# Layer 0 attention with one score bank for each lane, the head lane in its own bank, bias rows turned on TensorE, and another order

## The chip, the cores and the metric

The kernel runs on the 8 cores of one Trainium2 chip. Every core runs the same program on two of the 16 batches, and no core talks to another. The metric is the device time of the slowest core, in microseconds. Before the change it is 304.02 us (median of 3 runs, 302.63 to 304.19).

## The reference

A decoder of four layers, each with three residual steps, on x of shape (16, 128, 128) with a context of the same shape:

```
x = x + L0_attn(ln(x))      # 16 heads of 8, rotary positions, causal softmax
x = x + L0_xattn(ln(x))     # retention: a decay matrix times the squared context
x = x + L0_ffn(ln(x))       # 128 -> 512, butterfly products of 9 stages, gelu, 9 stages, 512 -> 128
x = x + L1_attn(ln(x))      # a filter from a fractal dimension of ln(x)'s first rows, and a code correction
x = x + L1_xattn, L1_ffn    # masked attention; 8 linear experts, 2 chosen
x = x + L2_attn, L2_xattn, L2_ffn   # relative positions; relu attention; attention plus 8 experts
x = x + L3_attn, L3_xattn, L3_ffn   # geodesic attention (arccos kernel); one-head attention; 8 experts with 512 hidden
```

The fractal dimension is taken over the first 1024 normed values of the whole x after layer 0, which are 8 tokens of batch 0. So every core needs those 8 tokens through layer 0.

## The kernel before

**Lanes.** A core has three lanes. Lanes 0 and 1 are its own two batches of 128 tokens. Lane 2, the head lane, carries the 8 tokens of batch 0 through layer 0 only. Then `fractal` (on all four compute engines) turns its x into the matrix `circ`, which both own lanes need for `filtered`, the third step of `filter_and_code` in layer 1.

**Chains.** Beside the lanes run two chains that multiply the butterfly factors together, seven stages each. `up_stages` makes each stage in two halves (L1744) in the banks `aside` and bank 2 of `core`, and ScalarE copies each half back (L1965). VectorE then applies the last two factors (`up_cross`, L1557 to L1865), TensorE turns the result and ScalarE writes `w_upT`. `down_stages` makes one stage of four products in bank 3 and VectorE copies it back (L1878). Its start waits for `down_cross` on GpSimd. The stage matrices come from HBM in six DMAs.

**Banks.** PSUM has eight banks: `own0`, `own1`, `own2` (also the bank for keys of both lanes), the four of `core`, and `aside`. An attention puts the scores of its four groups of four heads into the four banks of `core`. The order is: four masks (L459), four products of 32 contracted rows (L479) one after another, on VectorE for each group a maximum (L913) and a subtraction (L914) into `pT`, four transposes for each group back into the same bank (L488), an exponential for each group on ScalarE (L1273), and the products with the values (L508) into the lane's own bank. So one lane at a time has the banks. `holder` makes TensorE wait until a bank's last reader is done. The head lane goes the same way with 8 of 128 columns.

**Bias rows.** The bias vectors come as rows in a DMA of 336 KB. VectorE splits them into three bfloat16 parts over 96 partitions in five operations (L1850, L1853), and `add_row` adds one with a product of ones.

**Order.** Each engine's instructions are one stream. The strings in `ORDER` say, step by step, which lane or helper puts its next step into the stream, so a step that waits holds up all that stands behind it. In the string of TensorE 8 and 9 are filler products (`warm_up`, L1772, and `keep_warm`, L1779), 18 and 58 of them. The order of SP's loads stands in the code: x, first pack, wide, context, stages 0 and 7, biases, mask, other stages, rel, later weights.

**Layers 1 to 3.** In the old order lane 1 leads and lane 0 follows. Lane 1's attention of layer 0 comes first, and lane 0's masks are put in only after lane 1's retention step. The geodesic attention of layer 3 (`geodesic_attention`) has the cosines (L500) in the four banks of `core`, then logarithms, tangents and exponentials over 128x2048 values on ScalarE (L1345 to L1373) between two table loads (L110), and then the products with the values. The last step is `mlp_mixture`, with 128 products of L650 and as many of L662 in both lanes together.

Of the kernel before, what the change touches and what calls it, by code (L numbers as in the profile page):

```python
# [17 lines left out]
HEADS = 16  # L18
# [23 lines left out]
STAGES_OF = {0: 1, INNER_STAGES: 1, 1: 2, INNER_STAGES + 1: 2, 3: 4, INNER_STAGES + 3: 4}  # L42
# [16 lines left out]
        "01233233124420150111101000101100011011001001100",  # L59
    "sync":  # L60
        "11110200010",
    "tensor":
        "888888888888888828182122222322202223333431343343233433451242242121132101197171217211127171716771"
        "760000101090101016000010191010910991901191101110991901010111110100910109990119110190100000990919"
        "100100000111111109909090000001111199111101111190199900000000111991910101000110111000000010101110"
        "110101011100000001011191900901109909001000100900090900999999109191919110110111111111999010111001"
        "01111101101000010901900001000000001000000000",
    "vector":
        "110022122222222012222185588585456456422543222121121121212124080277117771171717117117717770707070"
        "701107010711710011100101101000001111101011000110011010100110111110111111111111010010000011110000"  # L70
        "000000000000000000000110111110111100111001111111100000100101111111000000111111110100000010111110"
        "100101011011110101101110100101010101000100110110010001000000000011111111111100010101010010111000"
        "011001111111101101010101000001001001001000101000000000000100000000000110010",
    "scalar":
        "213222232303333333333322311151512251551545554114100100101010110010101101001110100111001100111000"
        "011111011000000011111101000010011110111010100001000101010010001101100101011101010110111101110110"
        "00000000000010000",
# [48 lines left out]
def decoder_program(nc, dram, cols, out):  # L126

    with ExitStack() as whole:
# [18 lines left out]
        biases_in, mask_in = sem("biases_in"), sem("mask_in")  # L147
# [70 lines left out]
        bias_bf = sb("bias_bf", [96, cols["biases"]["bias_rows"][1]], BF16)  # L218
        ones_bf = sb("ones_bf", [96, 128], BF16)
# [32 lines left out]
        def bias_rows(name):  # L252
            a, n = cols["rows_of"][name]
            return bias_bf[:, a:a + n]
# [108 lines left out]
        def half_bank(half):  # L363
            return (aside, bank(2))[half]
# [1862 lines left out]
```

## Time and profile before

| what | us |
|---|---|
| median of three runs | 304.02 |
| the profiled execution | 302.52 |
| its span on the slowest core (core 7) | 300.5 |
| spans of the eight cores | 293.1 to 300.5 |
| TensorE busy | 238.1 (79%) |
| VectorE busy | 164.9 (55%) |
| ScalarE busy | 121.7 (40%) |
| GpSimd busy | 37.9 (13%) |
| mean granted TensorE clock, core 7 | 0.863 |

The span is from the first to the last instruction, and the 2.0 us between it and the time lie around it. A line of the profile names the engine, the line of the kernel, what is written and read, and how often. Where TensorE's instructions overlap in its pipeline, the distance between two starts says more than the duration. A float32 product is two instructions, so x8 is four products.

### The profile page before, as it was taken

The page shows a single profiled execution, that of the slowest core. Times are in us where ns is not written, and L with a number is a line of the kernel's source. Part 1 is how long each engine was busy: PE and PEld are TensorE (multiplying, and loading weights), DVE is VectorE, ACT ScalarE, POOL GpSimd, SP SyncE. Part 2 cuts the span into 40 slices and gives each one's busy share as a digit, 9 for nine tenths or more (in the row PEclk, how much of TensorE's full clock was granted, in tenths as well). Part 3 has the DMA queues.
Part 4 walks back from the last instruction along what each step waited for, and adds up shares of the span by engine and source line. Part 5 has one row for each costly group of instructions (what it writes and reads, how often), then busy time and mean ns, then how long its engine had stood idle before and what let it go on. Part 6 is the DMA issues. An engine that isn't in the chain of part 4 may idle for free.

```text
span 300.5 us, 4425 instructions; the slowest of 8 cores (293.1 to 300.5 us)
## 1 busy us (share of the span) xinstructions
PE 238.1 (79%) x1672; PEld 150.2 (50%) x1672; DVE 164.9 (55%) x504; ACT 121.7 (40%) x261; POOL 37.9 (13%) x74
## 2 busy tenths in 40 slices
PE   8699799888788896969797579678449726996796
PEld 2489556464364382337245346324114315694696
DVE  2526994774375955473538647847835661632222
ACT  1143046892271161025023233133992299433231
POOL 5560023111121010003002200200000000001000
PEclk9869999999799999699579957967955765999799
DMA  6999970000000007500830000000000000000000
GB/s 141 272 352 338 354 258 4 0 0 2 0 0 3 0 2 256 93 0 10 278 68 1 0 2 1 0 2 0 0 0 1 2 0 0 0 2 0 0 2 17
DMA packets 7670, 18.50 MB, mean 62 GB/s; under 512 B 497, under 2 KB 5633, under 8 KB 7009
## 3 DMA queue, kind: packets, MB, share of 16 engines
q1 hardware_dynamic: 7650, 18.23, 20.0%
q8 instruction: 13, 0.21, 0.3%
q14 instruction: 7, 0.06, 0.1%
HBM read 14.95 MB, written 3.28 MB: 61 GB/s over the span
## 4 chain that ended last, share of the span: by engine, by line
PE 48%; DVE 20%; ACT 15%; DMA 7%; issue 6%; SPq 2%; POOL 2%; POOLq 0%; DVEq 0%; ACTq 0%
PE own L650 5%; DVE pT L914 5%; DVE hs L913 4%; PE own L508 4%; PE core L662 4%; PE core L479 4%; DMA stages<-in_stages 4%; PE core L488 3%; PE core L469 3%; PE core L1824 3%; PE core L1744 3%; ACT L110 2%; DVE x_all L1011 2%; DMA sx<-shift 2%; PE core L451 2%
## 5 line engine op out<-in xcount | busy, mean ns | idle before, releaser
L913 DVE TENSOR_REDUCE hs<-core 128x4 f32<-128x512 f32 (+1 forms) x44 | 27.9, 634 | 23.6 <-PE core L479 23.6
L1507 POOL TENSOR_TENSOR rs<-mv,minus_half 128x1 f32<-128x1 f32 (+1 forms) x27 | 14.7, 548 | 181.5 <-DVE mv L853 181.5
L488 PE MATMUL core<-first,pT 128*128 128x128 f32 x160 | 28.3, 307 | 11.5 <-DVE pT L914 11.3
L1273 ACT ACTIVATE sx<-core 128x512 f32<-128x512 f32 (+1 forms) x44 | 24.1, 561 | 31.5 <-PE core L488 30.8
L488 PEld LDWEIGHTS core<-first,pT 128*128 128x128 f32 x160 | 19.2, 153 | 23.8 <-DVE pT L914 21.9
L914 DVE TENSOR_TENSOR pT<-core,hs 128x512 f32<-128x512 f32 (+1 forms) x44 | 28.2, 640 | 0.9
L508 PE MATMUL own<-sx,v 128*32 128x128 f32 (+1 forms) x416 | 23.8, 295 | 2.3 <-DVE v L1084 2.2
L1779 PE MATMUL aside<-warm 128*128 128x512 bf16 x58 | 22.4, 444 | 0.0
L508 PEld LDWEIGHTS own<-sx,v 128*32 128x32 f32 (+1 forms) x416 | 15.8, 119 | 12.1 <-issue 6.0
L650 PE MATMUL own<-xnT,later 128*128 128x128 f32 x128 | 20.4, 314 | 0.5 <-DVE gate L980 0.5
L390 PE MATMUL own<-first,xn 128*128 128x128 f32 (+1 forms) x24 | 8.1, 337 | 15.9 <-DVE xn L859 14.7
L650 PEld LDWEIGHTS own<-xnT,later 128*128 128x128 f32 x128 | 18.5, 225 | 1.2 <-DVE gate L980 0.7
L1011 DVE SCALAR_TENSOR_TENSOR x_all<-core,gate,x_all 128x128 f32<-128x128 f32 x32 | 11.0, 348 | 12.6 <-PE core L662 12.1
L1232 ACT COPY xnT<-own 128x128 f32<-128x128 f32 (+1 forms) x24 | 6.1, 256 | 28.3 <-PE own L390 28.3
L479 PE MATMUL core<-kX,qk 32*128 32x512 f32 (+1 forms) x88 | 15.4, 779 | 2.6 <-ACT qk L1251 1.5
L859 DVE TENSOR_SCALAR xn<-x_all,mv,rs 128x128 f32<-128x128 f32 (+2 forms) x27 | 10.2, 378 | 12.6 <-POOL rs L1507 12.5
L110 ACT ACT_TABLE_LOAD x13 | 16.7, 1283 | 0.9 <-PEq L2213 0.7
L1513 POOL TENSOR_TENSOR kX<-qk,first 128x512 f32<-128x512 f32 x10 | 10.5, 1051 | 51.0 <-ACT qk L1244 48.9
L390 PEld LDWEIGHTS own<-first,xn 128*128 128x128 f32 (+1 forms) x24 | 3.6, 149 | 22.6 <-DVE xn L859 17.0
L1779 PEld LDWEIGHTS aside<-warm 128*128 128x128 bf16 x58 | 6.3, 116 | 9.2 <-issue 8.6
L1278 ACT COPY sx<-own 128x256 f32<-128x256 f32 (+1 forms) x13 | 4.7, 360 | 15.0 <-PE own L508 15.0
L469 PE MATMUL core<-sx,first 128*128 128x512 f32 x16 | 10.4, 782 | 0.3 <-DMA sx<-shift 0.3
(265 smaller groups left out, 432.1 us busy)
## 6 DMA issues: line engine op xcount, KB each, us to landing
later<-in_later SPq DMA_DIRECT2D x1, 2404.5 KB, 22.3
later<-in_later SPq DMA_DIRECT2D x1, 2244.0 KB, 29.4
stages<-in_stages SPq DMA_DIRECT2D x2, 1024.0 KB, 14.6
later<-in_later SPq DMA_DIRECT2D x1, 2048.0 KB, 33.7
sx<-shift SPq DMA_DIRECT2D x8, 256.0 KB, 5.5
shift<-sx SPq DMA_DIRECT2D x2, 768.0 KB, 3.7
shift<-pT SPq DMA_DIRECT2D x2, 768.0 KB, 4.1
stages<-in_stages SPq DMA_DIRECT2D x2, 512.0 KB, 11.4
```

Source lines behind the costliest of these rows:

```text
L110: self.act.preload_act_table_set(name)
L469: nc.tensor.matmul(bank(g), ident, dshift[u][:, g * 512:g * 512 + 512], start=True, stop=False)
L479: nc.tensor.matmul(by_head(bank(g)[0:n, 0:PER_GROUP * n], PER_GROUP), qk[u][rows, 0:n], masked_keys(u)[rows], start=first, stop=True).then ...
L488: last = nc.tensor.transpose(out, rows, ident)
L508: last = nc.tensor.matmul(own[u][rows:rows + 32, t * 128:t * 128 + n], v32[u][0:n, pair, 2 * b:2 * b + 2, :], sx[u][0:n, h * 128:h * 128 + ...
L650: last = nc.tensor.matmul(plane(out, c), field("L3_ffn_W1")[:, a:a + 128], xnT[u][:, :], start=True, stop=True)
L913: yield from self.after(nc.vector.tensor_reduce(m, s, AX, ALU.max))
L914: nc.vector.tensor_tensor(group_heads(summed[u], g, n), s, per_head(m, n), ALU.subtract)\
L1011: return nc.vector.scalar_tensor_tensor(out=self.x[u], in0=y, scalar=gate[u][:, e:e + 1], in1=self.x[u], op0=ALU.mult, op1=ALU.add)
L1273: nc.scalar.activation(group_heads(sx[u], g, n), group_heads(core, g, n), ACT.Exp, scale=HSCALE)\
L1507: nc.gpsimd.tensor_tensor(rs[u][0:n, 1:2], mv[u][0:n, 1:2], minus_half[0:n, :], ALU.pow).then_inc(rstd_ready[u], 1)
L1779: nc.tensor.matmul(aside[:, :], warm[:, 0:128], warm[:, :], start=True, stop=True)
```

## The change

- **Own lanes in layer 0** (`lane_attention`, `narrow_attention`). Lane u has the one bank u of `core` for its scores: mask and product of group g together (`narrow_scores`), then VectorE's two operations, then the next group in the same bank. The transposes go to the lane's own bank (`narrow_transposed`), and ScalarE's exponential reads it there. Both lanes can be at their attention at the same time. Layers 1 to 3 keep the four banks.
- **Head lane.** All its results are in `own2`. One product with all 128 rows contracted makes the scores of 16 heads, against keys spread to 16 heads with the new field `head_of`. There is one maximum, one subtraction, 16 small transposes and one exponential, where there were four groups. VectorE takes its values (`head_keys_values`).
- **Chains.** The up chain has `aside` and bank 3, the down chain bank 2. The down chain's seven copies move from VectorE to ScalarE (`down_copies`).
- **Bias rows.** The 336 KB load is gone. The vectors are 8 columns in the first pack. GpSimd splits them in five small operations, TensorE turns one 128x128 tile, and VectorE writes all seven rows with one 128x896 operation out of bank 2.
- **Loads.** The stages come in eight DMAs of one or two, all ahead of the context. The mask follows the context.
- **Order.** All the strings are new. Fillers are 28 and 99. Lane 0 leads now.

```diff
+            def narrow_scores(self, u, g, taken):
+                self.holder.take(u, shift_ready[u], taken + g + 1)
+                nc.tensor.matmul(by_head(bank(u), PER_GROUP), ident_bf[:, :], over_four(causal_bf, SEQ), start=True, stop=False)
+                nc.tensor.matmul(by_head(bank(u), PER_GROUP), qk[u][group_rows(g), 0:SEQ], masked_keys(u)[group_rows(g)],
+                                 start=False, stop=True).then_inc(scores_psum[u], 1)
+            def narrow_transposed(self, u, g):
+                self.wait(shift_ready[u])
+                if g == 0:
+                    self.wait(v_ready[u])
+                else:
+                    self.wait(probs_ready[u])
+                for k in range(PER_GROUP):
+                    at = g * 512 + k * 128
+                    last = nc.tensor.transpose(plane(own[u], k), summed[u][:, at:at + 128], ident)
+                last.then_inc(shifted_psum[u], 1)
+            def narrow_attention(self, u):
+                taken = self.seen.count.get(shift_ready[u].num, 0)
+                self.wait(expanded[u])
+                for g in range(GROUPS):
+                    yield self.narrow_scores(u, g, taken)
+                    if g == 0:
+                        yield self.rope_values(u, SEQ)
+                    else:
+                        yield self.narrow_transposed(u, g - 1)
+                yield self.narrow_transposed(u, GROUPS - 1)
+                for g in range(GROUPS):
+                    yield self.narrow_values(u, g)
+                yield self.values_transpose(u)
+            def head_scores(self, u, n):
+                self.wait(expanded[u])
+                out = by_head(own[u][0:n, 256:256 + HEADS * n], HEADS)
+                nc.tensor.matmul(out, ident_bf[:, 0:n], causal_bf[:, None, 0:n].to_broadcast([SEQ, HEADS, n]),
+                                 start=True, stop=False)
+                nc.tensor.matmul(out, qk[u][:, 0:n], by_head(kX[u][:, :], HEADS), start=False, stop=True)\
+                    .then_inc(scores_psum[u], 1)
+                def bias_transpose():
+                    pe.wait_ge(bias_split, 4)
+                    t.holder.take(2, bias_parts, 1)
+                    nc.tensor.transpose(bank(2)[:, 0:128], bias_parted[:, :], ident).then_inc(bias_turned, 1)
+                    yield
-                load_tokens(ctx_all, "ctx", ctx_loaded)
                 for i, n in STAGES_OF.items():
                     sp.dma_start(stage_matrices(i, n), dram["stages"][:, i * HIDDEN0:(i + n) * HIDDEN0])\
                         .then_inc(stage_in[i], 16)
-                    if i == INNER_STAGES:
-                        sp.dma_start(bias_rest[:, :], dram["biases"]).then_inc(biases_in, 16)
-                        sp.dma_start(mask_raw[:, :], dram["mask"]).then_inc(mask_in, 16)
+                load_tokens(ctx_all, "ctx", ctx_loaded)
+                sp.dma_start(mask_raw[:, :], dram["mask"]).then_inc(mask_in, 16)
-                        nc.vector.tensor_copy(w_down[:, :], bank(3)).then_inc(down_taken, 1)
+                        nc.scalar.copy(w_down[:, :], bank(2)).then_inc(down_taken, 1)
```

The new order, read off the strings (a letter is one step of its lane). TensorE after the fillers: first steps of all three lanes, the head's scores, up stage 0, lane 0's first scores, the bias transpose, then up stages, lane 0's and lane 1's groups and the head's steps by turns. The first down stage stands behind lane 0's second group of transposes. The last down stage, the head's last product (`butterfly_out`) and lane 0's butterfly follow, with lane 1's last groups between them. In layer 1 lane 0 goes into its scores when lane 1 starts its filter. Further on the lanes' attentions take turns, and lane 1's whole layer 2 stands ahead of lane 0's cosines. Lane 1's cosines come 8 fillers and three small steps behind lane 0's, and its experts of layer 3 start inside lane 0's. GpSimd: both lanes' first key spreading comes behind the first half cross product, and the squares of the context stand ahead of the second cross product.

## Rows read from the trace of the kernel before

**Rows 1.** The page: its head, and busy time by engine.
```profile
span 300.5 us, 4425 instructions; the slowest of 8 cores (293.1 to 300.5 us)
PE 238.1 (79%) x1672; PEld 150.2 (50%) x1672; DVE 164.9 (55%) x504; ACT 121.7 (40%) x261; POOL 37.9 (13%) x74
```
**Rows 2.** Busy time by stretch: length, busy us by engine (instructions), granted clock, DMA share, GB/s.
```profile
18.00:37.00 19.00, 16.93 (x141) 14.70 (x141) 12.48 (x22) 5.45 (x17) 1.69 (x2) 0.94 1.01 345
...
190.00:228.00 38.00, 24.15 (x118) 10.32 (x117) 25.26 (x76) 21.33 (x35) 2.68 (x4) 0.74 0.00 1
228.00:258.00 30.00, 18.55 (x91) 10.80 (x91) 14.75 (x55) 19.97 (x34) 1.09 (x2) 0.65 0.00 1
```
**Rows 3.** TensorE in order of time: start us, duration us, what, idle before.
```profile
1.32 6.22 PE L1772 MATMUL aside<-warm 128*128 128x512 bf16 x16 [1.32 <-POOL warm L1589]
...
22.66 1.06 PE L1744 MATMUL core<-w_down,stages 128*128 128x128 f32 x8
23.55 0.61 PE L1744 MATMUL core<-w_up,stages 128*128 128x129 f32 x4
...
37.27 1.14 PE L479 MATMUL core<-kX,qk 32*128 32x512 f32 x8
```
**Rows 4.** The chain of waits in order of time: start us, us, what.
```profile
57.40 1.04 PE core L459 x4
...
154.06 0.86 PE core L469 x2
```
**Rows 5.** VectorE in order of time.
```profile
16.11 1.45 DVE L1850 CAST bias_bf<-bias_rest 96x896 bf16<-96x896 f32 x1 [1.44 <-DMA bias_rest<-in_biases]
...
38.43 0.69 DVE L913 TENSOR_REDUCE hs<-core 128x4 f32<-128x512 f32 x1 [0.26 <-PE core L479]
39.41 0.67 DVE L914 TENSOR_TENSOR pT<-core,hs 128x512 f32<-128x512 f32 x1
...
49.77 0.28 DVE L947 TENSOR_TENSOR x_all<-x_all,own 8x128 f32<-8x128 f32 x1 [3.39 <-PE own L398]
...
68.40 0.28 DVE L1947 COPY circ<-core 128x128 f32<-128x128 f32 x1
```
**Rows 6.** GpSimd in order of time.
```profile
17.15 1.53 POOL L1641 TENSOR_TENSOR wide_in<-down_mine,down_others 128x512 f32<-128x512 f32 x1
18.65 1.04 POOL L1513 TENSOR_TENSOR kX<-qk,first 128x512 f32<-128x512 f32 x1
```
**Rows 7.** TensorE in order of time: marks of the two lanes in layers 1 to 3.
```profile
69.35 0.49 PE L591 MATMUL own<-xnT,circ 128*128 128x128 f32 x2
...
79.71 2.09 PE L479 MATMUL core<-kX,qk 32*128 32x512 f32 x8
...
90.90 0.46 PE L591 MATMUL own<-xnT,circ 128*128 128x128 f32 x2 [0.23 <-ACT xnT L1232]
...
208.01 1.14 PE L500 MATMUL core<-kX,qk 32*128 32x512 f32 x8
...
237.15 1.88 PE L500 MATMUL core<-kX,qk 32*128 32x512 f32 x8
...
278.60 0.33 PE L390 MATMUL own<-first,xn 128*128 128x128 f32 x1 [1.10 <-DVE xn L859]
```
**Rows 8.** ScalarE in order of time, the two geodesic attentions.
```profile
210.49 1.15 ACT L1345 ACTIVATE pT<-sx,first 128x1024 f32<-128x1024 f32 x1 [0.29 <-DVE sx L1063]
...
223.80 2.17 ACT L1373 ACTIVATE sx<-sx 128x512 f32<-128x512 f32 x4
...
254.43 2.17 ACT L1373 ACTIVATE sx<-sx 128x512 f32<-128x512 f32 x4
```
**Rows 9.** TensorE and VectorE in order of time, the last experts.
```profile
291.63 1.06 PE L662 MATMUL core<-later,pT 128*128 128x128 f32 x8
292.52 1.06 PE L650 MATMUL own<-xnT,later 128*128 128x128 f32 x8
...
298.15 0.35 DVE L1011 SCALAR_TENSOR_TENSOR x_all<-core,gate,x_all 128x128 f32<-128x128 f32 x1 [0.53 <-PE core L662]
```

More of the change, by code:

```diff
@@ L252, in bias_rows @@
         def bias_rows(name):
[L253 to L254 removed]
+            at = list(BIAS_ROWS).index(name) * DIM
+            return bias_bf[:, at:at + DIM]
         def per_head(t, inner=SEQ):
@@ L363, in half_bank @@
         def half_bank(half):
-            return (aside, bank(2))[half]
+            return (aside, bank(3))[half]
         def half_columns(half):
@@ new lines, in head_turned, with head_attention @@
+            def head_turned(self, u, n):
+                self.wait(oT_ready[u])
+                for t in range(2):
+                    last = nc.tensor.matmul(own[u][0:n, t * 128:t * 128 + 128], oT[u][:, t * n:t * n + n], ident,
+                                            start=True, stop=True)
+                last.then_inc(o_psum[u], 1)
+            def head_attention(self, u, n):
+                yield self.head_project(u, n)
+                yield self.head_scores(u, n)
+                yield self.head_transposed(u, n)
+                yield self.head_values(u, n)
+                yield self.head_turned(u, n)
@@ L1121, in rope_attention @@
                 yield from self.rope(u, n)
-                yield from self.attention(u, n)
+                if u == HEAD_LANE:
+                    yield from self.head_keys_values(u, n)
+                    yield from self.head_shift(u, n)
+                else:
+                    self.seen.next(k_ready[u])
+                    self.seen.next(expanded[u])
+                    for g in range(GROUPS):
+                        yield from self.shift_scores(u, g, bank(u))
                 yield from self.normalise(u, n)
@@ L2072, in shifted_sines, with bias_parts_of_rows @@
     return np.concatenate([table[SEQ - 1:], np.zeros((1, DIM)), table[:SEQ - 1]]).T
-def stacked(rows):
-    out = np.zeros((96, rows.shape[1]), np.float32)
-    for i in range(3):
-        out[32 * i:32 * i + rows.shape[0]] = rows
-    return out
+def bias_parts_of_rows():
+    parts, at = np.zeros((128, len(BIAS_ROWS)), np.float32), 0
+    for row, names in enumerate(BIAS_ROWS.values()):
+        for _ in names:
+            parts[[at + part * BIAS_COLUMNS for part in range(3)], row] = 1.0
+            at += 1
+    return parts
 def lay_out(w):
```

234 lines of the change are left out of this document (150 added, 84 removed).

## The prediction

> **What bounds the kernel now.** I read the page first. No engine is full: TensorE is busy 79% of the span, VectorE 55%, ScalarE 40% [rows 1]. The chain of waits is spread over more than 650 pieces on all engines, so no single engine or line sets the end. What sets it is how two long dependent lanes fit into each other. So I went to the instructions in order of time and marked where each lane stands. The leading lane (1) reaches its filter, the first product with `circ`, at 69.35 us, its first layer 1 scores at 79.71 and its cosines at 208.01. The following lane (0) reaches its filter at 90.90 and its cosines at 237.15, and its last step at 278.60 [rows 7]. The last instruction that matters ends at 298.50 [rows 9]. The follower sets the end. It starts 21.6 us behind because its layer 0 attention cannot have the banks before the leader is done with them. Two things gate the leader: the banks (its scores come at 37.27, behind both chains) [rows 3] and `circ`, which is ready at 68.68, 18.6 us after the head lane's last addition at 50.05 [rows 5].
>
> **Layer 0: TensorE's sum.** In the new order everything up to the head lane's last product is one queue, so I add it up. Prices are distances between starts. A down stage takes 0.89, so an up half (half the columns) 0.45 [rows 3]. A 512-column float32 product takes 0.86 and a mask 0.26 (1.04 for four) [rows 4]. Four group products issued one after another take 1.07 to 1.14 altogether, not four times 0.86 [rows 3, 4]: they sit in four different sets of 32 rows and overlap. Alone in its bank a group overlaps nothing, so I price mask and product at 1.1. This is what one bank costs: 8 groups x 0.86 = 6.9 against 2 x 1.1 = 2.2, so 4.7 us more of TensorE in layer 0 (from below 0, if the engine overlaps other work; from above 4.7). I take 4.7. The head lane's single product gives back under 1 us.
>
> The Trainium skill speaks of this place: in "TensorEngine Tiling (Array Packing)", under Theoretical Speedup and Key Properties, small contractions run up to four at a time in separate row tiles, while a change of the tiling mode drains the engine. The 1.14 for four agrees with its factor. Its drain would come on top at each of the eight lone groups, and no row here shows it; by the page the change trades away just this speedup, and the sum above has it in.
>
> The items ahead of the head lane's last product: head lane 6.0, leader's whole attention 9.4 (4 groups 4.4, transposes 1.8, values 1.3, the rest 1.9), follower up to its third transposes 6.8, up chain 14 x 0.45 + 0.4 = 6.7, down chain 7 x 0.89 = 6.2, bias transpose 0.1. Together 35.2. The ten extra fillers run at the price of about 0.2 once warm (16 took 6.22, most of it cold [rows 3]), so the queue opens at 10.8 rather than 8.7, and the product ends at 46.0. I add 2 for stalls: 48. The stalls I can name: the bias transpose needs GpSimd's fourth small piece, which stands behind the key spreading and a cross product (1.53 and 1.04 [rows 6]), so it comes near 18; and the down chain. Its start needs the second cross product, now behind the context's landing: at 345 GB/s [rows 2], with 5.2 MB ahead of it, the context lands near 21, and the cross product ends at 26, where it ended at 18.7 [rows 6]. TensorE comes to the first down stage at 26.7, so that is just hidden. If it came 3 us later, all 3 would be lost.
>
> VectorE has room: it drops 1.45 and four more operations for the bias rows and seven copies, and gets one 128x896 operation of 1.0 to 1.45. A group costs it 0.64 + 0.64 [rows 5], and the cycle of one bank (product 1.1, two operations 1.3) is 2.4 us. The lanes alternate in it. ScalarE gets the seven copies of the down chain, each of 512 columns like a group's operation (I take 0.6); they lie beside TensorE's other steps.
>
> So the head lane gains only about 2 us. What it gains more is behind it: the 18.6 us to `circ` were shared with an attention of 8 VectorE operations of 0.64 = 5.1 and its exponentials. In the new order only the leader's and follower's last small steps stand between them, so I take 13. `circ` is ready at 61, 7.5 us earlier. The leader's first layer 1 scores come at 79.71 - 7.2 = **72.5**. The follower's filter stands about 11 steps behind the leader's and comes near 73, 18 us earlier.
>
> **Layers 1 and 2.** The code here is as before. From the first layer 1 scores to the leader's cosines the old order takes 208.01 - 79.71 = 128.3 us [rows 7]. Now lane 1's layer 2 must be all done ahead of lane 0's cosines, where before about 8 us of it came after. Against that the follower starts 11 us closer. From below: I walked the eight attentions slot by slot on the banks (8.5 to 11 us from one lane's scores to the other's), which gives 119. From above: 11 more than now, 139, if no slot closes up. I take 128.3, as the two effects are of one size. Cosines at 72.5 + 128.3 = **200.8**.
>
> **Layer 3.** ScalarE's geodesic work begins 2.5 us after the cosines and ends 17.9 us after them (208.01 to 223.80 + 2.1 [rows 7, 8]). The two lanes' ends, 225.9 and 256.5, are 30.6 us apart now, though the work is only 15.4 of ScalarE (210.49 to 225.9). TensorE's clock is 0.65 to 0.74 there [rows 2], so this is latency. With both cosines issued close together ScalarE runs one after the other: 17.9 + 15.4 + 2 for the steps between = 35.3 after the first cosines, so the second ends at 236.1. Before it was 48.5 after the first. From there to the last instruction was 298.50 - 256.5 = 42.0. Now: values, output and the one-head attention 16 (as the follower does them alone), then 24 products of 0.9 (16 own and 8 left of the leader's; 291.63 to 292.52 is one [rows 9]) = 21.5 and 1.5 at the end: 39. I add 2 for each of two places where an order made beforehand waits. Last instruction at 236.1 + 39 + 4 = 279.1. The span has 2.0 more for the store, and the profiled execution 2.0 more around it: 283.1 against its 302.52. The median shown is 1.5 above that execution; I give half of it, rounded down on account of the walk: **283**.
>
> **The rivals.**
> - *Everything closes up.* The bank slots give 119 and the stalls of 4 do not come: 283 - 9 - 4 = 270. For it: VectorE at 55% and the 30.6 us gap. Against: orders made beforehand seldom run as laid out.
> - *Only the shift.* The leader's 7 us arrive, but lanes closer together need as much more time in layers 1 and 2 as they save in layer 3 (139 rather than 128). 283 + 11 = 294. For it: eight attentions of two lanes share four banks; the distance of the lanes now lets one lane's transfers and experts lie beside the other's attention.
> - *Layer 0 does not get faster.* GpSimd's late cross product holds the down chain; TensorE stands at the first down stage, and the head lane's last product slips past 57. Then `circ` comes at 70, both lanes are gated as before, and with the follower's 10 us in hand it ends at 283 + 9 = 292, or with the dense middle at 303. For it: only 0.7 us between the cross product's end and its use.
> - *Slower.* One mechanism: the shared score banks in the lockstep. If a slot costs 14 us rather than 8.5 to 11, since each lane's masks and scores wait for the other's last exponentials, the eight slots push the leader's cosines out. The price is about 3 us for each of seven slots on the 128: cosines at 222. The point is there: cosines after 220 give an end after 298.5 and a time past 302.5. With 225, 308. For it: the new order puts one lane's scores right behind the other's fourth transposes in every stage. Against: now they already do so at 147 to 198 us, at 9 to 20 us a slot.
>
> **How the numbers follow.** My forecast, 283 (own range 276 to 289), has 0.42. Everything closes up (270, below 276) has 0.22. Only the shift (294), with the first part of the late layer 0, has 0.25. The case near no change (303), has 0.03, and slower 0.08. Within 0.5% (302.5 to 305.5) is about what a measurement of this kernel can tell from no change. So faster 0.89, same 0.03, slower 0.08. The range 269 to 298 leaves out some 0.07 below and 0.13 above.
>
> **What would show it.** Right: the filter product at about 62 in one lane and 73 in the other; TensorE over 90% busy from 11 to 48 us; lone groups 1.1 us apart at least; cosines near 201 and, a few us later, in the other lane; the two geodesic runs on ScalarE back to back, 33 us in all; last expert near 279. Wrong: the down chain's first stage waiting for GpSimd; the head lane's last addition after 52; slots on the score banks of over 11 us; a gap on ScalarE between the two geodesic runs; or the follower's experts starting over 24 us ahead of the end.

## The result, and the profile after

The changed kernel takes 289.43 us (median of four runs, 286.39 to 290.18). The kernel before takes 303.4 us on the same chip. The ratio is 0.950, with a 95% interval of 0.938 to 0.962. The forecast was 283, with a range of 269 to 298. So sign and range held, and the time was 6.4 us above the forecast. The profiled execution took 289.1 us, and its eight spans run from 274.8 to 286.5. Ratios leave out executions in which the cores of one die fell behind at a lower clock, and of run 2 below this leaves only one (289.32 us) and so no ratio.

Here is the page of the changed kernel for core 1, whose span is 0.2 us short of the longest (head, busy time by engine, granted clock in 40 slices, chain by engine), to be held against [rows 1]:

```profile
span 286.3 us, 4511 instructions; the slowest of 8 cores (274.8 to 286.5 us)
PE 240.6 (84%) x1715; PEld 149.8 (52%) x1715; DVE 156.8 (55%) x488; ACT 124.2 (43%) x264; POOL 38.2 (13%) x80
PEclk9999999996589999955997999979965768999999
PE 47%; DVE 24%; ACT 14%; DMA 5%; issue 3%; SPq 3%; POOL 2%; DVEq 0%
```

TensorE does as much as before (240.6 against 238.1 us) in a span that is 14 us shorter. VectorE has 8 us less. The gain is idle time taken out, not work. Each slice of the row of the clock is 7.2 us. Its first dip (6, 5, 8) is from 64 to 86 us, and most of what follows is about it. Two more are at 122 to 136 us and at 208 to 243. The cores differ in them:

```profile
core 0: 274.8 us, clock 0.938
...
core 4: 286.5 us, clock 0.905
```

The marks of the lanes on core 4, the slowest, are in the table of TensorE in order of time (start, duration, line, operands, idle before). They answer to [rows 3, 7]:

```profile
1.32 8.05 PE L1923 MATMUL aside<-warm 128*128 128x512 bf16 x28 [1.32 <-POOL warm L1720]
...
18.57 0.39 PE L715 MATMUL core<-causal_bf,ident_bf 128*128 128x512 bf16 x1
18.89 1.12 PE L716 MATMUL core<-kX,qk 32*128 32x512 f32 x2
19.94 0.39 PE L715 MATMUL core<-causal_bf,ident_bf 128*128 128x512 bf16 x1
...
27.64 1.16 PE L1895 MATMUL core<-wide_in,stages 128*128 128x128 f32 x8 [1.11 <-POOL wide_in L1773]
...
49.08 1.04 PE L590 MATMUL own<-w_down,pT 128*8 128x128 f32 x8
...
64.53 0.46 PE L598 MATMUL own<-xnT,circ 128*128 128x128 f32 x2 [0.45 <-ACT xnT L1351]
...
66.62 2.04 PE L582 MATMUL own<-xnT,w_upT 128*128 128x128 f32 x8
...
80.01 2.09 PE L486 MATMUL core<-kX,qk 32*128 32x512 f32 x8
...
82.95 0.77 PE L598 MATMUL own<-xnT,circ 128*128 128x128 f32 x2 [0.45 <-ACT xnT L1351]
...
205.34 1.14 PE L507 MATMUL core<-kX,qk 32*128 32x512 f32 x8 [0.41 <-DVE kX L1006]
...
220.33 2.09 PE L507 MATMUL core<-kX,qk 32*128 32x512 f32 x8 [2.44 <-DVE kX L1006]
```

The lanes are 18.4 us apart at the filter (64.53 and 82.95) and 15.0 at the cosines, where they were 21.6 and 29.1 [rows 7]. The same product of eight instructions takes 2.04 us at 66.62, where the head lane's took 1.04 at 49.08. On core 0 that stretch looks different:

```profile
63.86 0.46 PE L598 MATMUL own<-xnT,circ 128*128 128x128 f32 x2 [0.45 <-ACT xnT L1351]
...
65.96 1.13 PE L582 MATMUL own<-xnT,w_upT 128*128 128x128 f32 x8
...
74.09 1.14 PE L486 MATMUL core<-kX,qk 32*128 32x512 f32 x8
```

From filter to layer 1 scores core 0 needs 10.2 us (63.86 to 74.09), core 4 15.5 (64.53 to 80.01), and core 7 of the kernel before 10.4 (69.35 to 79.71 [rows 7]; 9.7 to 11.0 on its eight cores). Busy time by stretch shows the reason. The columns are those of [rows 2], the last three being granted clock, DMA share and GB/s:

```profile
core 4 of [0, 1, 2, 3, 4, 5, 6, 7], span 286.5 us
...
52.00:66.00 14.00, 11.12 (x83) 7.06 (x83) 10.71 (x55) 10.12 (x21) 2.71 (x5) 1.00 0.00 1
66.00:88.00 22.00, 20.53 (x70) 10.98 (x68) 7.39 (x21) 7.73 (x18) 2.10 (x3) 0.51 0.00 1
...
core 0 of [0, 1, 2, 3, 4, 5, 6, 7], span 274.8 us
...
66.00:88.00 22.00, 19.81 (x131) 11.69 (x132) 10.71 (x31) 11.95 (x27) 2.64 (x4) 1.00 0.01 1
```

Core 4's TensorE is at 1.2 GHz nearly all the way from 66 to 88 us, and does 70 instructions where core 0 does 131 at 2.4 GHz.

Where the gain lies shows best in the medians over the eight cores of the two profiled executions. The leader's first layer 1 scores come 4.2 us earlier (79.6 to 75.4), its cosines 7.0 (207.3 to 200.3), and the last instruction 14.6 (294.7 to 280.1). So up to layer 1 it is about 4 us, in layers 1 and 2 about 3, and behind the leader's cosines about 8.

### The profile page after: what moved, and what is told of

Same layout as the page of the kernel before. It is cut to its first block, busy times and chain, and to the rows that moved or that the text cites. A ratio compares the mean times of both kernels' runs of the same rounds, so it can differ in the third digit from the quotient of the medians.

```text
span 286.3 us, 4511 instructions; the slowest of 8 cores (274.8 to 286.5 us)
## 1 busy us (share of the span) xinstructions
PE 240.6 (84%) x1715; PEld 149.8 (52%) x1715; DVE 156.8 (55%) x488; ACT 124.2 (43%) x264; POOL 38.2 (13%) x80
## 4 chain that ended last, share of the span: by engine, by line
PE 47%; DVE 24%; ACT 14%; DMA 5%; issue 3%; SPq 3%; POOL 2%; DVEq 0%
DVE pT L1026 6%; DVE hs L1025 6%; PE own L657 5%; DMA ctx_all<-in_head_ctx 5%; PE core L669 5%; PE core L476 3%; DVE x_all L1123 3%; PE core L486 3%; PE core L1895 3%; PE core L458 3%; ACT L114 2%; PE aside L1930 2%; PE core L495 2%; PE core L1981 2%; PE own L515 2%
## 5 line engine op out<-in xcount | busy, mean ns | idle before, releaser
L1025 DVE TENSOR_REDUCE hs<-core 128x4 f32<-128x512 f32 x40 | 27.2, 680 | 27.0 <-PE core L486 19.7
L1930 PE MATMUL aside<-warm 128*128 128x512 bf16 x99 | 32.6, 432 | 0.0
L1026 DVE TENSOR_TENSOR pT<-core,hs 128x512 f32<-128x512 f32 x40 | 27.3, 683 | 0.7
L495 PE MATMUL core<-first,pT 128*128 128x128 f32 x128 | 21.2, 290 | 7.0 <-DVE pT L1026 6.7
L1392 ACT ACTIVATE sx<-core 128x512 f32<-128x512 f32 x32 | 18.9, 598 | 15.2 <-PE core L495 14.9
L515 PE MATMUL own<-sx,v 128*32 128x128 f32 x384 | 21.2, 289 | 4.4 <-DVE v L1196 4.4
L495 PEld LDWEIGHTS core<-first,pT 128*128 128x128 f32 x128 | 14.1, 145 | 17.3 <-DVE pT L1026 16.4
L515 PEld LDWEIGHTS own<-sx,v 128*32 128x32 f32 x384 | 14.2, 113 | 10.6 <-DVE v L1196 6.4
L1645 POOL TENSOR_TENSOR kX<-qk,first 128x512 f32<-128x512 f32 x10 | 10.4, 1039 | 44.0 <-ACT qk L1363 41.0
L657 PEld LDWEIGHTS own<-xnT,later 128*128 128x128 f32 x128 | 15.5, 192 | 0.6 <-DVE gate L1092 0.3
L959 DVE TENSOR_SCALAR xn<-x_all,mv,rs 128x128 f32<-128x128 f32 (+2 forms) x27 | 9.7, 363 | 10.4 <-POOL rs L1639 10.2
L486 PE MATMUL core<-kX,qk 32*128 32x512 f32 x64 | 10.1, 701 | 0.7 <-ACT qk L1370 0.7
L1397 ACT COPY sx<-own 128x256 f32<-128x256 f32 (+1 forms) x13 | 4.6, 357 | 13.6 <-PE own L515 12.9
L1981 PE MATMUL core<-later,lift 128*128 128x512 f32 (+1 forms) x18 | 10.1, 653 | 0.3 <-DVE fractal_tile L2067 0.3
## 6 DMA issues: line engine op xcount, KB each, us to landing
later<-in_later SPq DMA_DIRECT2D x1, 2048.0 KB, 29.1
```

Of the source, the lines that this page charges most:

```text
L486: nc.tensor.matmul(by_head(bank(g)[0:n, 0:PER_GROUP * n], PER_GROUP), qk[u][rows, 0:n], masked_keys(u)[rows], start=first, stop=True).then ...
L495: last = nc.tensor.transpose(out, rows, ident)
L515: last = nc.tensor.matmul(own[u][rows:rows + 32, t * 128:t * 128 + n], v32[u][0:n, pair, 2 * b:2 * b + 2, :], sx[u][0:n, h * 128:h * 128 + ...
L657: last = nc.tensor.matmul(plane(out, c), field("L3_ffn_W1")[:, a:a + 128], xnT[u][:, :], start=True, stop=True)
L1025: yield from self.after(nc.vector.tensor_reduce(m, s, AX, ALU.max))
L1026: nc.vector.tensor_tensor(group_heads(summed[u], g, SEQ), s, per_head(m, SEQ), ALU.subtract)\
```

## The experiments

The times of a kernel before that stand beside a run are from the same chip and hour. Experiments 1 to 4, 5 to 8 and 9 to 12 ran side by side.

**1. The changed kernel again**, with no edit.

> The changed kernel once more, as the yardstick for the runs on this chip. Every theory: 286 to 290 us, ratio 0.95 to the kernel before. If the slowest core is set by where its clock is halved, the spans of the eight cores lie 8 to 12 us apart again, and the longest belongs to a core with a long halved stretch between the leader's filter and the follower's, or late in the span.

Measured: 287.01 us (284.18 to 290.40), kernel before 304.46. Its profiled execution has spans of 277.0 to 284.0. The result repeats. The spread between cores that run one program is 7.0 us here, short of the 8 to 12 that were expected; the slowest core (0) needs 10.8 us from filter to scores, so its lag lies behind that stretch.

**2 to 4. Are the additional fillers the gain?** The change raised the late fillers from 58 to 99. Run 2 takes all of them out of the new order, run 3 out of the old one, and run 4 doubles 41 of the old order's 58. In TensorE's strings (9 is a late filler):

```diff
-            "111619106710101797600091010701101000000119910101770100...   (2, new order)
+            "111611067101017760001010701101000000111010177010...
-            "76000010109010101600001019101091099190119110111099190...   (3, old order)
+            "600001010010101600001011010101011110111010101011111...
-            "...100910109990119110190100000990919"                        (4, old order)
-            "100100000111111109909090000001111199...
+            "...100910109990119110190100000999909"
+            "919910010000011111110999909909900000...
```

> The changed kernel without its 99 late filler products. Theory 'lanes' (the gain comes from the follower's earlier layer 0): the gap to the old kernel without its late fillers stays 11 to 16 us, so if that takes 306, this takes 290 to 295. Theory 'clock' (the gain comes from 99 fillers where there were 58, since they keep TensorE's clock up): this loses at least 10 us against the changed kernel and comes within 5 us of the old kernel without fillers.

> The old kernel without its 58 late filler products. Both theories: slower than before by what the fillers bring it, 2 to 8 us (305 to 312). It is the partner of the changed kernel without fillers: 'lanes' expects 11 to 16 us between the two, 'clock' less than 5.

> The old kernel with 41 of its late fillers doubled, so with 99 as in the changed one, at the old places. 'Lanes': 300 to 304 us, as the places idle already and 41 x 0.2 us of filler mostly fit in. 'Clock': 298 or less, with a mean granted clock of 0.90 or more on all cores against 0.86 to 0.89 before.

Measured: run 2 296.47 us (289.32 to 298.36), run 3 317.79 (ratio 1.039, 1.030 to 1.047), run 4 302.41 (0.994, 0.990 to 0.999). Without any late filler the medians are 21 us apart, and the slowest execution of the new order (298.36) is 16 us ahead of the fastest of the old one (314.33). The first is more than the 11 to 16 expected, and both are far from the 5 of the clock theory. Given the number of the new order, the old one gains 1.7 us of the 14, though the mean granted clock of its cores rises with them (0.85 to 0.90 before, 0.87 to 0.92 in run 4). The late fillers do matter in both: 13 us in the old order (2 to 8 expected), and 9.5 by the medians in the new one, though only 2.3 by its fastest execution. But they are not the difference between the two kernels.

The ten additional fillers at the start (28 for 18) were not taken out in any run. From 10 to 18 us the granted clock is 1.00 on all eight cores of the changed kernel, where it was 0.52 to 0.77 before; from 18 to 24 us it is 1.00 on six cores (0.76 and 0.77 on the other two), where it was 0.50 to 0.89. So a part of what layer 0 brings may be theirs.

**5. The follower's attention of layer 0 behind the head lane's last product**, in the orders of all four compute engines (TensorE's is shown). This undoes what the single banks make possible, and puts the follower's groups among the small steps that lead from the head lane to `circ`:

```diff
-            "...020123320a33020123333002041302034312343034100001204130401240125010"
+            "...020123320a33020233330020430203432343034000020430402402115061101106"
```

> The changed kernel, with the follower's four groups of layer 0 (lane 1) moved in every engine's stream behind the head lane's last product, so that the two lanes no longer share layer 0. Theory 'two lanes in layer 0 at once': the head lane's last product comes 4 to 5 us earlier (3 groups of 1.37 leave the queue), circ and the leader's filter 3 to 4 us earlier, but the follower's filter 3 to 6 us later, and the end is the same or up to 6 us later (287 to 295): what the follower has early in layer 0 is worth more than the queue it costs. Rival 'the gate on circ is all': the end moves with the leader, 3 to 4 us earlier (283 to 285).

Measured: 311.43 us (310.52 to 313.67), ratio 1.023 (1.019 to 1.028): slower than the kernel before, and 16 us beyond the 295 that was expected at most. On TensorE and, for the first and last step from the head lane to `circ`, on VectorE, core 4:

```profile
46.29 1.04 PE L590 MATMUL own<-w_down,pT 128*8 128x128 f32 x8 [0.97 <-ACT w_down L2137]
47.42 0.27 DVE L1059 TENSOR_TENSOR x_all<-x_all,own 8x128 f32<-8x128 f32 x1 [0.39 <-PE own L405]
...
71.36 0.29 DVE L2094 COPY circ<-core 128x128 f32<-128x128 f32 x1
...
73.40 0.46 PE L598 MATMUL own<-xnT,circ 128*128 128x128 f32 x2 [0.45 <-ACT xnT L1351]
...
100.44 0.77 PE L598 MATMUL own<-xnT,circ 128*128 128x128 f32 x2 [0.45 <-ACT xnT L1351]
...
220.67 1.14 PE L507 MATMUL core<-kX,qk 32*128 32x512 f32 x8 [0.41 <-DVE kX L1006]
...
235.66 2.09 PE L507 MATMUL core<-kX,qk 32*128 32x512 f32 x8 [2.44 <-DVE kX L1006]
```

The head lane's last product is only 2.8 us earlier than in the changed kernel, though four groups have left the queue ahead of it. Yet the leader's filter is 8.9 us later, the follower's 17.5, and the leader's cosines 15.3. From the head lane's last addition to `circ` it is now 24.0 us (22.5 to 26.8 over the eight cores), where the changed kernel has 13.6 on all of them. A lane that is late holds the other lane, because both stand in the same streams: the follower's attention now stands between the steps that make `circ`. The granted clock is lower as well, 0.66 to 0.75 from 90 to 112 us against 0.92 to 1.00. The run does not part the two, nor does it test the follower's place alone. The cosines are again 15.0 us apart. So that distance comes from the order of the later layers, not from when the follower leaves layer 0.

**6. Each lone group's product twice** (the scores of layer 0 are then doubled, and the output is another one):

```diff
-                nc.tensor.matmul(by_head(bank(u), PER_GROUP), ..., start=False, stop=True).then_inc(scores_psum[u], 1)
+                for _ in range(2):
+                    last = nc.tensor.matmul(by_head(bank(u), PER_GROUP), ..., start=False, stop=(_ == 1))
+                last.then_inc(scores_psum[u], 1)
```

> The changed kernel with each lone group product of layer 0 made twice (the scores come out doubled, so layer 0's attention is another one). 8 more products of 1.05 us, 7 of them ahead of the head lane's last product. If TensorE's queue is what sets layer 0 (my sum): the head lane's last product at 56 instead of 49, circ 6 to 8 us later, the end 5 to 8 us later (293 to 297). If the chains or VectorE set it: the head lane's product under 3 us later and the end within 2 us.

Measured: 297.81 us (294.27 to 298.24), ratio 0.979 (0.976 to 0.982). The head lane's last product starts at 57.8 to 58.4 on the eight cores (changed kernel: 48.4 to 49.6), the leader's filter at 73.2 to 74.5 (63.9 to 65.1), and the median is 8.4 us above the changed kernel's (10.8 above that of run 1). So up to the head lane's last product layer 0 is one queue on TensorE, and what is put into it reaches the end nearly one for one. At the head lane's product the delay is 9.2 us on core 4, more than the 7 expected (56 for 49). Eight lone groups stand ahead of it, not seven, and there is a second part. Busy time by stretch, core 4:

```profile
18.00:28.00 10.00, 10.00 (x66) 5.00 (x65) 4.71 (x9) 1.23 (x5) 5.19 (x7) 0.80 1.03 342
28.00:37.00 9.00, 9.00 (x44) 6.29 (x43) 2.16 (x4) 3.17 (x9) 0.00 (x0) 0.84 0.98 327
```

Eight products at 0.86 are 6.9 us. The granted clock of 0.80 and 0.84 takes 10 x 0.20 + 9 x 0.16 = 3.4 more (on core 4 of the changed kernel it is 1.00 in both). The first lone group comes 0.9 later to begin with (16.34 for 15.41). Pauses of 1.5 us between 18 and 52 us, 1.1 of them ahead of the first down stage, are now covered. Together that is 9.7; measured are 9.2 (49.08 to 58.24).

**7. The context loaded behind the second piece of the stages**, not behind all eight:

```diff
                 for i, n in STAGES_OF.items():
                     ...
+                    if i == 1:
+                        load_tokens(ctx_all, "ctx", ctx_loaded)
-                load_tokens(ctx_all, "ctx", ctx_loaded)
```

> The changed kernel with the context loaded behind the second piece of the stage matrices instead of behind the last. GpSimd's squares no longer wait until 23 us, the second cross product ends near 21 instead of 27.6, and TensorE's 1.1 us stall at the first down stage goes. Queue theory: head lane's last product and circ 1 us earlier, end 1 us earlier. Rival (late down chain is what holds the head lane): 3 us or more. If the later stage pieces are now late: up stages 3 or 5 wait, and nothing is gained.

Measured: 284.25 us (281.65 to 285.84), ratio 0.931 (0.924 to 0.938). GpSimd's second cross product ended at 23.1 instead of 27.6, so the down chain did not wait, and the head lane's last product came at 47.6 to 48.6, 0.7 earlier in the median of the cores. That is less than the 3 to 5 us between the median times; what the rest is, this run doesn't pin down. Its profiled execution falls into two sorts of cores, 276.6 to 280.9 us (cores 1 to 5) and 282.7 to 282.9 (cores 0, 6 and 7). One core of each, by stretch:

```profile
core 0 of [0, 1, 2, 3, 4, 5, 6, 7], span 282.7 us
...
52.00:66.00 14.00, 11.12 (x81) 6.51 (x79) 10.35 (x53) 9.91 (x22) 2.61 (x4) 0.98 0.00 1
66.00:74.00 8.00, 7.93 (x27) 5.40 (x26) 1.78 (x8) 2.73 (x6) 0.55 (x1) 0.50 0.01 2
...
core 2 of [0, 1, 2, 3, 4, 5, 6, 7], span 276.6 us
...
52.00:66.00 14.00, 10.73 (x72) 6.70 (x67) 9.95 (x50) 9.91 (x22) 2.62 (x4) 1.00 0.01 2
66.00:74.00 8.00, 6.72 (x42) 3.86 (x40) 2.71 (x10) 3.69 (x12) 2.10 (x3) 1.00 0.00 0
```

Up to 66 us they do the same work, and core 0 is 0.84 us behind (filter at 63.86 and 63.02) after a stretch at 0.57 from 21 to 25 us. Then one has 1.2 GHz and the other 2.4. From filter to layer 1 scores the first needs 15.4 us and the second 10.2. These two differences make up the 6.1 us between their spans.

**8. 29 more fillers between 50 and 80 us** in the changed order, behind each small step of the lanes there:

```diff
-            "111619106710101797600091010701101000000119910101770100...
+            "111619991069710910199797699909909909991099109970999119909919...
```

> The changed kernel with 29 more fillers among the steps between the head lane's last product and the leader's first layer 1 scores (50 to 80 us). If the halved clock there (up to 24 us of it on one core) is due to TensorE's pauses at 52 to 66 us: no core has a halved stretch before 90 us, the leader's first scores come at 74 to 76 on all cores, the longest spans fall, 283 to 286. If it is not due to them: the halved stretches stay and the 29 fillers cost up to 6 us more (290).

Measured: 286.13 us (285.63 to 286.85), ratio 0.940 (0.936 to 0.944). On every core filter to scores takes 12.0 us and the granted clock is 1.00 from 52 to 90 us. Core 4:

```profile
52.00:90.00 38.00, 35.63 (x239) 21.15 (x242) 21.60 (x85) 22.18 (x49) 5.37 (x9) 1.00 0.01 1
```

In the profiled executions of the changed kernel, run 1 and run 7, 12 of 24 cores have a halved stretch between 66 and 80 us; in those of runs 8, 11 and 12, with fillers in TensorE's pauses, none of 24 has. So fillers there remove it. Why it falls on some cores only, the pauses do not tell: from 52 to 66 us core 0 of the changed kernel was busy 10.72 us and kept the clock, core 4 11.12 and lost it. And 29 are too many (12.0 instead of 10.2): the leader's first scores come at 76.3 to 80.5, not at 74 to 76. Now seven of the eight cores have 0.65 to 0.70 at 112 to 135 us, where the changed kernel had 0.70 to 0.71 on four. The median gains little, 0.9 to 3.3 us.

**9 and 10. The steps to `circ` 3.7 us later**, by seven small powers on GpSimd ahead of the fractal's exponent, in the new order (9) and in the old one (10):

```diff
+                    for _ in range(7):
+                        nc.gpsimd.tensor_tensor(slow_scratch[0:HEAD_ROWS, _:_ + 1], head_r[:, 0:1], minus_half[0:HEAD_ROWS, :], ALU.pow)
```

> The changed kernel with seven more powers (about 0.53 us each, 3.7 in all) on GpSimd in the head lane's fractal, so that only circ comes later and nothing else grows. Theory 'the lanes are tied, and layer 0's gate carries 1:1 to the end': leader's and follower's filters, cosines and the end all 3 to 4 us later, 290 to 292. Rival 'the follower's own chain sets the end': the leader's filter 3.7 later, the follower's under 2, the end under 2 us later (287 to 289).

> The old kernel with the same seven powers. If in the old order circ was what gated the end, it is 3 to 4 us slower (307 to 308). If, as I forecast, the follower's late layer 0 set its end: the leader's filter 3.7 later, the follower's and the end at most 2 us later (304 to 306).

Measured: run 9 294.99 us (293.63 to 297.18), ratio 0.973 (0.968 to 0.978); run 10 308.29 us (307.01 to 310.56), ratio 1.013 (1.008 to 1.017), which is 3.8 us. In run 10, core 7, on VectorE and TensorE:

```profile
54.97 0.41 DVE L1903 TENSOR_SCALAR fractal_tile<-x_all,fractal_tile 8x128 f32<-8x128 f32 x1 [3.53 <-POOL fractal_tile L1666]
...
64.36 0.69 DVE L913 TENSOR_REDUCE hs<-core 128x4 f32<-128x512 f32 x1 [1.03 <-PE core L479]
...
213.39 1.14 PE L500 MATMUL core<-kX,qk 32*128 32x512 f32 x8 [0.19 <-ACT sx L1273]
...
241.29 1.14 PE L500 MATMUL core<-kX,qk 32*128 32x512 f32 x8 [0.42 <-DVE kX L894]
```

The second of these lines in the kernel before, core 7:

```profile
59.63 0.69 DVE L913 TENSOR_REDUCE hs<-core 128x4 f32<-128x512 f32 x1 [1.03 <-PE core L479]
```

Both lanes' cosines move by 5.4 and 4.1 us against [rows 7], and the follower's filter by 4.4, though it came 22 us after `circ`. But the powers delay more than `circ`. The steps that make `circ` stand in VectorE's stream among those of the follower's attention of layer 0, VectorE stood 3.53 us ahead of the first of them, and the follower's first maximum (L913) comes 4.7 us later, as `circ` does (68.68 to 73.41). So in the old order a wait at this place reaches both lanes. Whether `circ` or the follower's own attention was the gate, run 10 cannot tell, since both moved. In the new order the delay costs 5.6 to 8 us (against 289.43 and 287.01), more than the 3 to 4 expected: the delay itself, and more time at the halved clock (0.64 to 0.88 at 52 to 66 us on all cores, 1.00 before). The two parts were not measured apart.

**11 and 12. The early context, and fewer fillers in the pauses.** Run 11 puts ten between 52 and 72 us, run 12 also 18 between 95 and 125:

```diff
-            "111619106710101797600091010701101000000119910101770100000171070...   (11)
+            "111619106971091019797699090909109109709110100000011991010177010...
-            "...171070111011090110101110110171919010199"                         (12)
-            "900001119100009999191999111999111110000099099900101...
+            "...017107011101109909110101110911"
+            "017199199909190199990000111991990000999999919919999911199911...
```

> The changed kernel with the context early and 10 fillers (rather than 29) in TensorE's pauses between 52 and 72 us. Clock theory: no core has a halved stretch at 66 to 80 us, where three of eight had one with the context early and ended 6 us after the others; the leader's filter to scores is 10.2 to 11 us on all cores, and the slowest core falls to about 279, time 281 to 283. Rival (the halving is a matter of chance and only moves): the spread of the cores and the time stay (284).

> As the one before, with 18 more fillers among the steps at 95 to 125 us, ahead of the follower's position products, where all cores ran at half clock (0.50 at 114 to 130). Clock theory: the leader's first layer 2 scores come 4 to 6 us earlier after the follower's layer 1 scores (37 instead of 42), time 277 to 280. Rival: these fillers stand in the way of real steps (18 x 0.2 = 3.8 us) and the clock falls anyway: 284 to 288.

Measured: run 11 284.14 us (283.15 to 290.63), ratio 0.934 (0.929 to 0.938); run 12 281.57 (280.57 to 283.35), ratio 0.927 (0.923 to 0.931). In run 11 filter to scores is 10.4 to 10.5 on all cores, so the first dip is gone at almost no cost, yet the time equals that of run 7 and misses the 281 to 283 expected. It is the 284 of the rival, by which the halving only moves; that holds in part. Core 7 by stretch, run 11:

```profile
90.00:110.00 20.00, 16.79 (x116) 10.05 (x117) 13.21 (x48) 6.88 (x19) 1.10 (x2) 0.80 0.00 1
110.00:135.00 25.00, 22.94 (x137) 11.35 (x135) 8.13 (x22) 4.17 (x12) 2.59 (x3) 0.68 0.65 189
```

and run 12:

```profile
90.00:110.00 20.00, 17.64 (x134) 9.58 (x134) 15.26 (x55) 7.10 (x20) 1.10 (x2) 1.00 0.07 29
110.00:135.00 25.00, 21.55 (x162) 11.10 (x161) 11.48 (x23) 5.39 (x14) 3.63 (x4) 0.93 0.71 188
```

The later dip was not new: at 112 to 135 us the clock is 0.70 on all eight cores in run 7 and on five in run 11. What came on top in run 11 is 0.77 from 90 to 112 us on cores 4 and 7, where run 7 had 0.92 to 1.00. These two need 45.7 and 45.8 us from the follower's layer 1 scores to the leader's of layer 2, against 41.9 to 43.0 in run 7, and so lose there most of the 5 us that the slowest core had gained. In run 12 it is 37.1 to 39.1 (37 expected), and the clock at 112 to 135 us is 0.93 or more on all cores. With both dips filled the eight spans are 274.1 to 279.7. At 281.57 us run 12 just misses the 277 to 280 expected, and is the fastest of all kernels here: 7.3% under the kernel before and below the changed one, whose interval begins at 0.938 where that of run 12 ends at 0.931. From runs 7 and 11 its interval is not quite parted (they begin at 0.924 and 0.929).

## Why the prediction was right, and where not

The sum step by step, on core 4 (the slowest) and as the median of the eight cores.

| step | forecast | core 4 | median |
|---|---|---|---|
| TensorE's queue opens | 10.8 | 9.3 | 9.5 |
| mask and product of a lone group | 1.1 | 1.37 (18.57 to 19.94) | 1.37 |
| head lane's last product ends | 48 | 50.1 | 49.9 |
| from there to `circ` | 13 | 14.0 | 14.0 |
| `circ` | 61 | 64.1 | 63.9 |
| leader's filter | 62 | 64.5 | 64.3 |
| leader's first layer 1 scores | 72.5 | 80.0 | 75.4 |
| from there to its cosines | 128.3 | 125.3 | 124.1 |
| cosines to the end of the second geodesic work | 35.3 | 35.3 | 35.3 |
| from there to the last instruction | 43 | 43.9 | 43.9 |
| last instruction | 279.1 | 284.5 | 280.1 |

**Layer 0.** The queue was read rightly: TensorE is 96% busy from 10 to 52 us, and run 6 shows that it sets the head lane. The lone group was mis-sized, 1.37 for 1.1: the mask takes 0.32 for 0.26, and the product 1.05 (18.89 to 19.94), where I had put the 0.86 of a full one. Eight times 0.27 is 2.2 us. That equals the miss at the head lane's product (50.1 for 48), but by luck: the queue also opened 1.5 us early, since the additional fillers fell in part into a wait of 1.13 us for the first pack that stood there before, and from there to the product's end it is 40.8 us, not 37.2. The lone groups are 2.2 of these 3.6; the up chain, 7.6 for 6.7, is 0.9, and the rest is in small steps. The Trainium skill, "TensorEngine Tiling (Array Packing)", Key Properties, says that a switch of the tiling mode drains the engine. The 0.19 above 0.86 points that way, but no run here separates a drain from anything else. The two stalls came as named: the bias transpose at 16.78, and the first down stage 1.11 behind GpSimd. I had given the latter 0.7 us of cover; the cross product ended at 27.58, not 26. Run 7 takes that stall away. "The head lane gains only about 2 us" was too much: its last addition ends at 50.5, where it was 50.05 [rows 5], so the single banks and the new order won nothing up to there. What was gained is behind it, on VectorE (start, duration, line):

```profile
50.21 0.27 DVE L1059 TENSOR_TENSOR x_all<-x_all,own 8x128 f32<-8x128 f32 x1 [0.38 <-PE own L405]
...
63.81 0.27 DVE L2094 COPY circ<-core 128x128 f32<-128x128 f32 x1
```

13.6 us against 18.6 before [rows 5], forecast 13. The reason given, the attention that shared these steps, is borne out by run 5: with the follower's groups back among them it is 24.0.

**The step that failed: from `circ` to the scores.** I took over the old 10.4 us. The old trace had that stretch at 0.92 of the clock:

```profile
66.00:88.00 22.00, 18.62 (x122) 10.31 (x122) 11.27 (x33) 9.44 (x23) 3.16 (x5) 0.92 0.00 1
```

In the new one it is 10.2 us on a core at 2.4 GHz and 15.5 on the slowest. The forecast had no term for the granted clock here, and none for the spread between the eight cores. On the slowest core the last instruction is 5.4 us late: 2.5 at the filter, 5.0 in this stretch and 0.9 behind the second geodesic work, less 3.0 that layers 1 and 2 took less than forecast. Runs 7, 8, 11 and 12 show that the stretch goes with the clock, and that the halving can be got rid of. The median of the spans is 282.1, 1.0 above the forecast's 281.1, and that is closer than the steps are: the scores 2.9 us late and layers 1 and 2 4.2 us too long cancel each other.

**"The follower sets the end" fell in part.** It is last. But the lanes are tied by their common streams, so its lead or lag does not set the end by itself: by run 5 a late follower pushes the leader back, and from the leader's cosines to the last instruction it is 79.2 to 82.1 us on every core of the changed kernel and of runs 1, 5 to 9, 11 and 12, whatever the follower did before. What gated the old order, `circ` or the follower's late attention, stays open (run 10). The follower's filter was forecast at 73 and came at 75.9 to 83.0, behind the leader's layer 1 scores, so it carried the same dip.

**Layers 1 and 2.** 128.3 was between the two ends that I gave, 119 and 139. Measured were 119.6 to 125.3 on the eight cores, so the two effects that I had called of one size were not: the lanes closed up by 3 to 9 us. Before it was 125.2 to 128.3 on the eight cores, and the 128.3 of core 7 their longest. From layer 2 on the slots on the score banks are 8.5 to 15.4 us long on core 4, so neither 14 us throughout nor the 8.5 to 11 of the walk came true everywhere. A slot of over 11 us had been named as a sign of being wrong, as had the down chain's wait for GpSimd; both came, and neither brought the end outside the range.

**Layer 3** brought about half of the gain. From the leader's cosines to the last instruction it is 79.2 us (80.4 and 80.5 on two cores), where it was 90.5 on core 7 and the forecast 78.3. But the 90.5 is the longest of the eight cores before (87.2 to 90.5, median 87.4); in the medians it is 8.2 us of 14.6. From slowest to slowest core the leader's cosines moved by only 2.7 us (208.01 to 205.34), in the medians by 7.0. ScalarE shows it, against [rows 8]:

```profile
207.87 1.15 ACT L1478 ACTIVATE pT<-sx,first 128x1024 f32<-128x1024 f32 x1 [3.48 <-DVE sx L1175]
...
222.96 2.17 ACT L1506 ACTIVATE sx<-sx 128x512 f32<-128x512 f32 x4
225.04 1.13 ACT L1478 ACTIVATE pT<-sx,first 128x1024 f32<-128x1024 f32 x1
...
238.44 2.17 ACT L1506 ACTIVATE sx<-sx 128x512 f32<-128x512 f32 x4
```

The second run of logarithms starts in the instruction after the first lane's last exponential. The two ends are 15.5 us apart, 30.6 before. "Cosines a few us later in the other lane" was wrong (15.0), and it cost nothing: ScalarE was the bound, with one gap of 0.55 us (at 213.6) between the first logarithm and the last exponential. From the leader's cosines to the last product it is 78.7 us on cores 0 and 4, and the same in run 5 on core 4, whatever happened in layer 0. No run puts the old order of layers 1 to 3 into the new kernel, so that this order brings the gain is read from the two traces and not tested by itself.

**The rivals.** "Only the shift" (294) named the wrong mechanism: the lanes did not lose time to each other in layers 1 and 2 (124.1 us in the median, 127.7 before). "Layer 0 does not get faster" named the late cross product, which is there, at 1.1 us and not 11. The slower rival, lockstep on the score banks, did not come.

## What to carry to other kernels

Two lanes in one kernel share each engine's stream, so a wait in it moves both (runs 5 and 10); ask of a reordering how far apart it puts the lanes where one engine is the bound, rather than what it does to one lane. A sum from one trace needs a term for the stretches where the granted clock may fall, and for the slowest core: look at the pauses of TensorE ahead of a dense stretch, and price that stretch at both levels. When a few products in such a pause take the dip away, look at the dips behind it, since here the first alone paid nothing (284.14 against 284.25) and both together 2.6 to 2.7 us in the medians. And compare a part of two traces over all cores: the slowest core alone made layer 3's gain 11.3 us, the medians make it 8.2.

## What the runs showed of the hardware

- Cores that run the same instructions less than 1 us apart are granted different clocks afterwards: 0.51 and 1.00 from 66 to 88 us (cores 4 and 0, filters 0.67 us apart), 0.50 and 1.00 from 66 to 74 us (cores 0 and 2 in run 7, 0.84 apart). The stretch costs the slower core 5.2 to 5.3 us of the 11.7 and 6.1 us between their spans.
- A stretch at 1.2 GHz isn't a sign of an idle engine: core 4's TensorE was busy 20.5 of 22.0 us in it, since the same work took twice as long (2.04 for 1.04).
- In run 6 core 4 was granted 0.80 and 0.84 (0.51 from 24 to 31 us) while TensorE was busy 10.00 of 10.00 and 9.00 of 9.00 us, as in the 8 us before. All eight cores had it there, at 0.51 to 0.66. What it answered to is open. The one thing changed was that more of the time went to products of 32 contracted rows; but cores 5 and 7 of the changed kernel, without it, also had 0.77 and 0.76 from 18 to 24 us, busy 6.00 of 6.00. The Trainium skill, "TensorE: Matmul & The Clock Gate", Part 1, ties the ratio to how busy the array has been of late. Run 8 agrees with that; this stretch, by the profile's busy time (10.00 of 10.00), does not.
- A lone product of 32 rows and 512 columns takes 1.05 us (18.89 to 19.94), four of them in different rows 1.14 together [rows 3], a second lone one in the same rows 0.86 (two take 1.91 in run 6, 20.68 to 22.59).
